# Two transformer layers on one core: the gating moved ahead of a residual sum, a projection moved into the next round, the next batch normalised early

## The chip, the cores and the metric

The kernel runs on one core of a Trainium2 chip. The metric is device microseconds of one execution; a lower time is better. All five engines are used: TensorE (PE in the profile, its weight loads PEld), VectorE (DVE), ScalarE (ACT), GpSimd (POOL) and SyncE (SP, which only issues DMAs here).

## The reference, cut to what matters

Four batches of 256 tokens with 256 features go through two layers. Each layer adds an attention and a feed-forward block, both fed by the same normalised input, to the residual stream:

```python
xn = layernorm(x);  x = x + L0_attn(xn) + L0_ffn(xn)     # softmax attention; gelu blocks chosen by a router
xn = layernorm(x);  x = x + L1_attn(xn) + L1_ffn(xn)     # linear attention in chunks of 128; 8 experts, top 2

# L1_attn, the part that the change moves
o    = lightning_attn(rotate(silu(xn @ Wq)), rotate(silu(xn @ Wk)), xn @ Wv)
gate = xn @ Wg1 @ Wg2
g    = o * sigmoid(gate)
g    = g * rsqrt(mean(g * g over 16 features of a head) + 1e-6) * norm_weight
L1_attn = g @ Wo
```

## The kernel before

Each engine has its own instruction list, written by hand; engines meet through semaphores only, and each runs its list strictly in order. A wait at the head of a list holds everything behind it on that engine.

The work is in rounds. Round b (`two_layers(b, more)`, b = 1, 2, 3; `more` is true for 1 and 2) runs the first layer of batch b beside the linear attention and the routing of the second layer of batch b-1. Before the rounds stands a prologue with the first layer of batch 0; after them comes a tail, in which 23 tiles of tokens go through their experts while the last batch's linear attention is finished. Functions named `a_` belong to the first layer, those named `b_` to the second.

Products of full precision are made of three matmuls (`mm3`, line 226): a high part (rounded by ACT) and a low part (the remainder, by DVE or POOL) of each operand. So each such product needs a transposition on TensorE (line 505), a copy on ACT for the high part (line 1021) and a subtraction for the low part (line 1302 on DVE, line 450 on POOL).

The parts of a round that the change touches, in the order of the kernel before:

- **Round's end on TensorE.** Transposition of the attention's output (`a_turn_cat`), three fills, transposition of the router's mask (`a_mask`), two fills, the first layer's projection (`a_project`), transposition of the second layer's attention output (`b_turn_back`, line 808), the start of the next batch's feed-forward (`a_start`: mask wait, products, two mask products (line 594), the first attention scores (line 620)), nine fills, transposition of the normalised batch (`b_turn`), transposition of the gated attention output (`b_turn_cat`), six fills, and its projection (`b_project`). A fill (line 499) is a 128x512 matmul whose result nobody reads.
- **Round's end on DVE.** Sigmoid of the gate and the expert weights (`b_sigmoid`, `b_weights`), the residual sum (`a_residual`, line 1401), statistics, gating (`b_gated`, lines 1592 to 1596), squares and their means (lines 1601 to 1607), the masked gelu (`a_masked`, line 1366), twelve steps of a reciprocal square root (`rsqrt`, lines 1231 to 1239), the normalised batch (`b_normed`, line 1296), the normalised gate (`b_gated_norm`, line 1614), low parts, the score maxima (line 1372), and the second layer's residual sum (`b_residual`, line 1623).
- **Round's start on TensorE.** The three products of the second layer's q, k and v (`b_product`), each followed by two heads of the first layer's scores, then the narrow products (`b_narrow`). Scores of a head wait for the maximum of the head two before it, since they share a PSUM bank.
- **ACT** turns q and k with Silu (`b_qkv`, lines 1077 and 1079) at the round's start; Silu, Gelu and Exp each need a load of the function table when they take turns. `h_hi[:, 1, :]` is used both by `b_project` and by the feed-forward's second block (`a_high(b, 1)`), so the latter waits for the projection (`out1`).
- **POOL** makes the low parts of the feed-forward (`hidden_low`), then rotates k (`rotate_k`, lines 437 to 444), then adds a bias, in that order.
- The next batch's normalisation (`a_normed`, line 1269) stands on DVE between the sixth and the seventh pair of score maxima.

Of the kernel before, what the change touches and what calls it, by code (L numbers as in the profile page):

```python
# [84 lines left out]
def build(nc, A, out):  # L85
    with ExitStack() as ctx:
# [405 lines left out]
        def _(pe):  # L492
# [109 lines left out]
            def a_start(b):  # L602

                pe.wait_ge(S["mask_t"], b + 1)
                a_hidden(b, 0)
                a_products(b, 1)
                a_products(b, 2)
                a_masks(b, 1)
                a_scores(b, 0)
# [286 lines left out]
            a_start(1)  # L896
            b_turn(0)
            weights(3, True)
# [3 lines left out]
            def two_layers(b, more):  # L902
# [3 lines left out]
                for pair, name in enumerate(("wq1", "wk1", "wv1"), 1):  # L906
                    b_product(b - 1, name)
                    a_scores(b, pair)
# [27 lines left out]
                if more:  # L936
                    fill(bank[3], 3)
                    a_mask(b + 1)
                    fill(bank[3], 2)
                else:  # L940
                    fill(bank[3], 6)
                a_project(b)
                b_turn_back(b - 1)
                if more:
                    a_start(b + 1)
                    fill(bank[7], 9)
                    b_turn(b)
                    b_turn_cat(b - 1)
                    fill(bank[5], 6)
                    b_project(b - 1)  # L950
# [63 lines left out]
        def _(act):  # L1014
# [60 lines left out]
            def b_qkv(b):  # L1075
                act.wait_ge(S["wq1_ps"], b + 1)
                act.activation(a1[:, 0:512], bank[6][:], ACT.Silu).then_inc(S["silu"], 1)
                act.wait_ge(S["wk1_ps"], b + 1)
                act.activation(a1[:, 512:1024], bank[7][:], ACT.Silu).then_inc(S["silu"], 1)
                copy(v1[:, :, 0:D], bank[5][:].rearrange("p (j d) -> p j d", j=NJ), "v1", ("wv1_ps", b + 1))  # L1080
# [77 lines left out]
            def two_layers(b, more):  # L1158
                b_qkv(b - 1)
# [17 lines left out]
                if more:  # L1177
                    b_turn(b)
                    b_project(b - 1)
                    act.wait_ge(S["out1"], b)  # L1180
                    a_high(b + 1, 1)
# [35 lines left out]
        def _(dve):  # L1217
# [455 lines left out]
            a_masked(1, 0)  # L1673
            rsqrt(NJ * H, NJ * H + NJ, 3)
            b_normed(0)
            low_part(t1_lo, bank[6][:], t1_hi, "t1_lo", "t1_hi", 1)
            a_masked(1, 1)
            a_score_maxima(1, 0)

            def two_layers(b, more):  # L1680


                for pair in range(1, 4):
                    a_score_maxima(b, pair)
# [8 lines left out]
                if more:  # L1693
# [179 lines left out]
```

## Time and profile before

| what | value |
|---|---|
| three timed runs | 410.44, 413.91 and 414.26 us; median 413.91 us |
| the profiled execution | 411.19 us, of which the span in the trace is 409.4 us |
| mean granted TensorE clock | 0.947 of full speed |
| busy share of the span | PE 81%, PEld 57%, DVE 63%, ACT 37%, POOL 27% |
| chain that ended last, by engine | PE 52%, DVE 25%, DMA 9%, issue 5%, ACT 4% |

Times in the trace are counted from the span's start, which lies 1.8 us (411.19 less 409.4) short of the execution's own time. The busy shares are averages over the prologue (to about 78 us), the three rounds (about 78 to 271 us) and the tail; what an edit is worth is read from the stretch in which it lies.

### The profile page before, as it was taken

To read this page: it belongs to the slowest core of one execution; us is meant where nothing else is said; L and a number is where in the kernel's file an instruction comes from. 1 tells how busy PE (TensorE), PEld (TensorE's weight loads), DVE (VectorE), ACT (ScalarE), POOL (GpSimd) and SP (SyncE) were. 2 spreads that over 40 slices of the span, in tenths; PEclk is the share of its full clock that TensorE was granted. 3 is DMA by queue.
4 is the path that set the end of the run, shared out by engine and by line. 5 is a ranking of instruction groups with operands and counts; after the bars stand their busy time and mean duration, and the time that the engine had idled before them with its cause. 6 is when DMAs were issued, how large, how long until landed. Compare 5 with 4: busy or idle time off the path is not lost.

```text
span 409.4 us, 6534 instructions
## 1 busy us (share of the span) xinstructions
PE 333.3 (81%) x2256; PEld 234.7 (57%) x2256; DVE 257.1 (63%) x691; ACT 149.7 (37%) x270; POOL 108.7 (27%) x122
## 2 busy tenths in 40 slices
PE   1854888779999989988989988988786799989920
PEld 0832563668773768873677872477552455656510
DVE  4688736378878797888787881678721344362316
ACT  2611337335356323546424345503141223333300
POOL 3574430017312015504011713002110111222220
PEclk9985999899999999999999998999998899999975
DMA  7970029699772300065300057070229321221025
GB/s 247 374 225 4 0 85 292 173 301 279 242 107 62 85 2 0 2 110 98 76 14 2 2 78 128 2 303 32 77 48 147 86 76 53 73 65 39 28 105 203
DMA packets 39936, 44.25 MB, mean 108 GB/s; under 512 B 8157, under 2 KB 36783, under 8 KB 39776
## 3 DMA queue, kind: packets, MB, share of 16 engines
q1 hardware_dynamic: 36592, 37.74, 36.1%
q0 software_dynamic: 2624, 5.96, 4.6%
q8 instruction: 19, 0.31, 0.3%
q10 hardware_dynamic: 688, 0.13, 0.3%
q14 instruction: 13, 0.11, 0.1%
HBM read 19.19 MB, written 15.64 MB: 85 GB/s over the span
## 4 chain that ended last, share of the span: by engine, by line
PE 52%; DVE 25%; DMA 9%; issue 5%; ACT 4%; SPq 4%; ACTq 1%; DVEq 0%; POOLq 0%
PE bank L226 17%; PE bank L839 10%; DVE nm L1372 4%; PE bank L857 4%; PE bank L792 3%; SPq L295 3%; PE bank L671 3%; DMA q_hat<-qk_sp 2%; PE bank L620 2%; PE bank L660 2%; PE bank L505 2%; DMA back<-xs_scratch 2%; DMA arena<-ys_scratch 2%; PE bank L778 2%; PE bank L499 2%
## 5 line engine op out<-in xcount | busy, mean ns | idle before, releaser
L450 POOL TENSOR_TENSOR h_lo<-arena,h_hi 128x512 fp32r<-128x512 f32 x16 | 20.5, 1281 | 115.9 <-ACT h_hi L1021 115.8
L1372 DVE TENSOR_REDUCE nm<-bank 128x2 f32<-128x512 f32 x64 | 40.6, 683 | 11.1 <-PE bank L620 10.9
L424 POOL DMA_INDIRECT ys_scratch<-q_hat,back x23 | 22.8, 990 | 82.9 <-ACT q_hat L1021 80.0
L226 PE MATMUL bank<-t_hi,w_hi 128*128 128x256 f32 x120 | 39.2, 327 | 6.7 <-ACT ex L1035 2.7
L1547 DVE TENSOR_TENSOR q_hat<-bank,q_hat 128x256 f32<-128x256 f32 x23 | 9.7, 424 | 54.8 <-ACT q_hat L1148 54.8
L1021 ACT ACTIVATE arena<-bank 128x512 f32<-128x512 f32 (+2 forms) x48 | 24.2, 506 | 33.1 <-PE bank L792 12.2
L226 PE MATMUL bank<-t_lo,w_hi 128*128 128x256 f32 x120 | 34.8, 290 | 0.0
L226 PE MATMUL bank<-t_hi,w_lo 128*128 128x256 f32 x120 | 34.4, 287 | 0.0
L1574 DVE TENSOR_TENSOR arena<-bank,c_decay 128x512 f32<-128x512 f32 x32 | 21.7, 688 | 15.4 <-PE bank L778 15.4
L226 PE MATMUL bank<-w_hi,h_hi 128*128 128x256 f32 x96 | 29.9, 311 | 0.8 <-DVE h_lo L1302 0.4
L499 PE MATMUL bank<-w_hi 128*128 128x512 f32 x112 | 30.4, 406 | 0.0
L226 PEld LDWEIGHTS bank<-t_hi,w_hi 128*128 128x128 f32 x120 | 24.0, 200 | 9.2 <-ACT ex L1035 3.6
L620 PE MATMUL bank<-k_hat,q_hat 96*128 96x256 bf16 x128 | 22.1, 284 | 8.0 <-DVE nm L1372 7.3
L226 PE MATMUL bank<-w_lo,h_hi 128*128 128x256 f32 x96 | 27.9, 291 | 0.0
L226 PE MATMUL bank<-w_hi,h_lo 128*128 128x256 f32 x96 | 27.8, 289 | 0.0
L660 PE MATMUL bank<-q_hat,k_hat 98*128 98x512 bf16 x64 | 23.3, 398 | 4.8 <-ACT ex L1058 2.2
L839 PE MATMUL bank<-ex,arena 128*128 x48 | 26.1, 671 | 1.3 <-ACT k_hat L1021 1.3
L1058 ACT ACTIVATE ex<-bank 128x512 f32<-128x512 f32 x36 | 20.3, 595 | 17.6 <-PE bank L660 17.4
L857 PE MATMUL bank<-ex,q_hat 128*128 x92 | 24.1, 385 | 0.8 <-ACT q_hat L1021 0.7
L226 PE MATMUL bank<-w_hi,t_hi 128*128 128x256 f32 (+2 forms) x80 | 22.5, 282 | 1.8 <-DVE t_lo L1302 1.8
L226 PEld LDWEIGHTS bank<-t_lo,w_hi 128*128 128x128 f32 x120 | 23.9, 199 | 0.3
L226 PEld LDWEIGHTS bank<-t_hi,w_lo 128*128 128x128 f32 x120 | 23.8, 198 | 0.0
(226 smaller groups left out, 797.2 us busy)
## 6 DMA issues: line engine op xcount, KB each, us to landing
xs_scratch<-q_hat SPq DMA_DIRECT2D x9, 1028.0 KB, 12.9
q_hat<-qk_sp SPq DMA_DIRECT2D x48, 128.0 KB, 3.6
ex<-in_experts SPq DMA_DIRECT2D x8, 768.0 KB, 10.9
k_hat<-qk_sp SPq DMA_DIRECT2D x24, 128.0 KB, 3.6
arena<-xs_scratch SPq DMA_DIRECT2D x23, 128.0 KB, 2.0
ex<-in_w SPq DMA_DIRECT2D x2, 1024.0 KB, 7.4
arena<-ys_scratch SPq DMA_DIRECT2D x4, 512.0 KB, 5.9
c_decay<-in_c_decay POOLq DMA_DIRECT2D x1, 1024.0 KB, 7.0
```

The costliest lines, as they stand in the source:

```text
L226: ins = pe.matmul(dst, lhs[a], rhs[b], start=first and i == 0, stop=last and i == 2, skip_group_check=True)
L424: pool.indirect_dma_start(ys_dram, bass.IndirectOffsetOnAxis(ap=back[:, k:k + 1], axis=0), y_sb[k % 2], None, bounds_check=2 * NTOK - 1, o ...
L450: pool.tensor_tensor(out=h_lo[:, i % 2, :], in0=hm[i % 2], in1=h_hi[:, i % 2, :].bitcast(F32), op=ALU.subtract).then_inc(S["h_lo"], 1)
L499: pe.matmul(dst[:, :], w_hi[:, 0:P], w_hi[:, 0:512], start=True, stop=True)
L620: last = pe.matmul(bank[3 * (h % 2)][:, j * T:(j + 1) * T], q_hat[0:KS, slot(h), j * P:(j + 1) * P], k_hat[0:KS, h // HPG, :], start=True, ...
L660: pe.matmul(bank[3 * (n % 2)][:, :], k_hat[0:KM, g, kt * P:(kt + 1) * P], q_hat[0:KM].rearrange("p (h g) t -> p h g t", g=G)[:, 2 * quarte ...
L839: last = pe.matmul(made[k % 2][:, :], xs_t[k % 2][:, c * P:(c + 1) * P], ex[:, bass.ds(at + 2 * c * D, 2 * D)], start=c == 0, stop=c == NC ...
L857: last = pe.matmul(bank[4][:, 0:D], g_t[k % 2][:, c * P:(c + 1) * P], ex[:, bass.ds(at + (4 + c) * D, D)], start=c == 0, stop=c == NC - 1)
L1021: act.activation(dst, src, cp).then_inc(S[done], 1)
L1058: act.activation(ring[n % 7], bank[3 * (n % 2)][:], ACT.Exp, scale=1.0 / HD).then_inc(S["probs"], 1)
L1372: dve.tensor_reduce(nm[:, :, slot(h):slot(h) + 1], bank[3 * (h % 2)][:].rearrange("p (j t) -> p j t", j=NJ), AX.X, ALU.max).then_inc(S["ma ...
L1574: tt(ring1[n % 3].rearrange("p (h t) -> p h t", h=4), bank[5 + n % 2][:].rearrange("p (h t) -> p h t", h=4), consts["decay"][:, four * 4:( ...
```

## The change

On TensorE `b_turn_cat` and `b_project` leave the round's end and stand in the next round, between the products of q, k and v; the product of v then waits for the second layer's residual sum (`x2`), since both use bank 5. `b_turn_back` goes ahead of the first layer's projection. The first products of `a_start` no longer wait for the mask, its second mask product goes behind `b_turn`, and the fills of a round go from 20 to 10 (of the last round from 6 to 3); two are added in the prologue. On ACT the high part of the gated output and the wait for `out1` go between and behind the Silus of the next round, and the first Silu gets a second wait (`og`). On DVE the sigmoid and the expert weights go ahead of the rotation of the next batch, the gating ahead of the first layer's residual sum, the normalised batch ahead of the masked gelu, the next batch's normalisation and the second layer's residual sum to the start of the next round. No operation of DVE, ACT or POOL is added or removed, and no DMA is touched.

```diff
 def a_start(b):                                   # TensorE
+    a_products(b, 0)
     pe.wait_ge(S["mask_t"], b + 1)
-    a_hidden(b, 0)
+    a_masks(b, 0)
     a_products(b, 1)
     a_products(b, 2)
-    a_masks(b, 1)
     a_scores(b, 0)
...
     a_start(1)
+    fill(bank[7], 2)
     b_turn(0)
+    a_masks(1, 1)
...
 def two_layers(b, more):                          # TensorE
     b_ready(b - 1)
-    for pair, name in enumerate(("wq1", "wk1", "wv1"), 1):
-        b_product(b - 1, name)
-        a_scores(b, pair)
+    b_product(b - 1, "wq1")
+    if b >= 2:
+        b_turn_cat(b - 2, bank[5])
+    a_scores(b, 1)
+    b_product(b - 1, "wk1")
+    if b >= 2:
+        b_project(b - 2)
+    a_scores(b, 2)
+    if b >= 2:
+        pe.wait_ge(S["x2"], b - 1)
+    b_product(b - 1, "wv1")
+    a_scores(b, 3)
...
     a_turn_cat(b)
-    if more:
-        fill(bank[3], 3)
-        a_mask(b + 1)
-        fill(bank[3], 2)
-    else:
-        fill(bank[3], 6)
-    a_project(b)
     b_turn_back(b - 1)
     if more:
+        a_mask(b + 1)
+    else:
+        fill(bank[3], 3)
+    a_project(b)
+    if more:
         a_start(b + 1)
-        fill(bank[7], 9)
+        fill(bank[7], 5)
         b_turn(b)
-        b_turn_cat(b - 1)
-        fill(bank[5], 6)
-        b_project(b - 1)
+        a_masks(b + 1, 1)
+        fill(bank[7], 5)
...
-def b_qkv(b):                                     # ScalarE
+def b_qkv(b, beside=None):
     act.wait_ge(S["wq1_ps"], b + 1)
+    if beside is not None:
+        act.wait_ge(S["og"], beside + 1)
     act.activation(a1[:, 0:512], bank[6][:], ACT.Silu).then_inc(S["silu"], 1)
+    if beside is not None:
+        b_project(beside, bank[5])
     act.wait_ge(S["wk1_ps"], b + 1)
     act.activation(a1[:, 512:1024], bank[7][:], ACT.Silu).then_inc(S["silu"], 1)
+    if beside is not None:
+        act.wait_ge(S["out1"], beside + 1)
+        a_high(b + 1, 1)
...
 def two_layers(b, more):                          # VectorE
-    for pair in range(1, 4):
-        a_score_maxima(b, pair)
+    a_score_maxima(b, 1)
+    if more:
+        a_normed(b + 1)
+    if b >= 2:
+        b_residual(b - 2)
+    a_score_maxima(b, 2)
+    a_score_maxima(b, 3)
...
     a_score_maxima(b, 5)
-    if more:
-        a_normed(b + 1)
     a_score_maxima(b, 6)
...
     b_state(b - 1)
+    b_sigmoid(b - 1)
+    b_weights(b - 1)
     if more:
         a_rope(b + 1)
...
-    b_sigmoid(b - 1)
-    b_weights(b - 1)
+    if more:
+        b_gated(b - 1)
     a_residual(b)
     dve.wait_ge(S["x1"], b + 1)
     b_statistics(b)
     b_variance(b)
     if more:
-        b_gated(b - 1)
         b_squares(b - 1)
         b_mean_squares(b - 1)
-        a_masked(b + 1, 0)
         rsqrt(0, NJ * H + NJ, b + 3)
         b_normed(b)
+        a_masked(b + 1, 0)
+        low_part(t1_lo, bank[6][:], t1_hi, "t1_lo", "t1_hi", b + 1)
         b_gated_norm(b - 1)
+        a_score_maxima(b + 1, 0)
         a_masked(b + 1, 1)
-        low_part(t1_lo, bank[6][:], t1_hi, "t1_lo", "t1_hi", b + 1)
-        b_low_cat(b - 1)
-        a_score_maxima(b + 1, 0)
-        b_residual(b - 1)
+        b_low_cat(b - 1, bank[5])
```

In the prologue the masked gelu of batch 1 goes behind `b_normed(0)` in the same way, and its second half behind the first score maxima.

## Rows read from the trace of the kernel before

**Rows 1.** The chain that ended last, end of round 1: start us, us, what

```profile
143.17 0.42 DVE arena L1592
...
144.42 0.70 DVE arena L1601
...
146.08 0.69 DVE arena L1366
...
147.56 1.29 DVE rs L1238
...
151.27 1.26 PE bank L505 x8
...
154.03 3.07 PE bank L226 x24
```

**Rows 2.** Timeline of TensorE, same stretch: start us, us, instruction, tile, shapes, count

```profile
140.89 1.04 PE L808 MATMUL bank<-c_ident_f,arena 128*128 128x128 f32 x8
...
141.69 0.36 PE L226 MATMUL bank<-t_hi,w_hi 128*128 128x256 f32 x1
...
148.01 0.39 PE L594 MATMUL bank<-ex,narrow 16*128 16x256 bf16 x2
...
148.32 0.61 PE L620 MATMUL bank<-k_hat,q_hat 96*128 96x256 bf16 x4
...
148.69 2.33 PE L499 MATMUL bank<-w_hi 128*128 128x512 f32 x9
...
155.52 0.28 PE L226 MATMUL bank<-w_hi,t_hi 128*128 128x256 f32 x1
```

**Rows 3.** Timeline of POOL, same stretch

```profile
147.52 1.27 POOL L450 TENSOR_TENSOR h_lo<-arena,h_hi 128x512 fp32r<-128x512 f32 x1 [21.88 <-ACT h_hi L1021]
```

**Rows 4.** Timeline of DVE, same stretch

```profile
139.16 0.42 DVE L1580 TENSOR_SCALAR arena<-arena 128x512 f32<-128x512 f32 x1
...
140.35 0.16 DVE L1514 TENSOR_TENSOR cws<-cws 128x2 f32<-128x2 f32 x1
...
147.33 0.19 DVE L1237 TENSOR_TENSOR rs<-rs 128x34 f32<-128x34 f32 x1
...
150.48 0.73 DVE L1296 TENSOR_SCALAR ex<-x_all,mv,rs 128x256 f32<-128x256 f32 x2
...
152.60 0.69 DVE L1302 TENSOR_TENSOR t_lo<-bank,t_hi 128x512 fp32r<-128x512 f32 x1 [0.18 <-ACT t_hi L1021]
...
155.72 0.69 DVE L1623 TENSOR_TENSOR x_all<-bank,x_all 128x512 f32<-128x512 f32 x1 [0.64 <-PE bank L226]
```

**Rows 5.** Timeline of ACT at the start of round 2: table load and first Silu

```profile
156.38 1.28 ACT L1077 ACT_TABLE_LOAD   x1
157.67 0.60 ACT L1077 ACTIVATE arena<-bank 128x512 f32<-128x512 f32 x1
```

**Rows 6.** Timelines of DVE and TensorE at the last score maxima of round 2

```profile
171.72 1.31 DVE L1269 TENSOR_SCALAR ex<-x_all,mv,rstd 128x256 f32<-128x256 f32 x2
172.94 2.47 DVE L1372 TENSOR_REDUCE nm<-bank 128x2 f32<-128x512 f32 x4
...
174.28 0.39 PE L620 MATMUL bank<-k_hat,q_hat 96*128 96x256 bf16 x2 [0.21 <-DVE nm L1372]
```

**Rows 7.** Timeline of DVE in round 2, the first instruction of the rotation

```profile
185.67 0.48 DVE L1324 SCALAR_TENSOR_TENSOR ex<-bank,c_bqk,ex 128x256 f32<-128x256 f32 x1 [1.45 <-PE bank L226]
```

**Rows 8.** Timelines in round 2: POOL's rotation of k, DVE's, and TensorE behind them

```profile
162.93 2.38 DVE L1411 TENSOR_TENSOR arena<-arena,c_sin 128x256 f32<-128x256 f32 x2
...
164.24 0.79 POOL L444 TENSOR_TENSOR arena<-arena,c_decay_k 128x256 f32<-128x256 f32 x1
...
170.53 1.04 PE L505 MATMUL bank<-c_ident_f,arena 128*128 128x128 f32 x8
```

**Rows 9.** Two stretches: length, busy us per engine (instructions), granted clock, DMA share, GB/s

```profile
80.00:82.00 2.00, 2.00 (x12) 2.00 (x11) 0.77 (x3) 0.00 (x0) 0.00 (x0) 0.50 1.05 285
...
137.00:156.00 19.00, 17.58 (x122) 14.03 (x119) 16.46 (x59) 6.11 (x10) 1.27 (x1) 1.00 0.09 25
```

More of the change, by code:

```diff
@@ L1158, in two_layers @@
             def two_layers(b, more):
-                b_qkv(b - 1)
+                b_qkv(b - 1, b - 2 if b >= 2 else None)
                 a_ffn(b, 2)
@@ L1178, in two_layers @@
                     b_turn(b)
-                    b_project(b - 1)
-                    act.wait_ge(S["out1"], b)
-                    a_high(b + 1, 1)
             for b in range(1, B - 1):
@@ L1672, in _ @@
             b_variance(0)
-            a_masked(1, 0)
             rsqrt(NJ * H, NJ * H + NJ, 3)
             b_normed(0)
+            a_masked(1, 0)
             low_part(t1_lo, bank[6][:], t1_hi, "t1_lo", "t1_hi", 1)
+            a_score_maxima(1, 0)
             a_masked(1, 1)
-            a_score_maxima(1, 0)
             def two_layers(b, more):
-                for pair in range(1, 4):
-                    a_score_maxima(b, pair)
+                a_score_maxima(b, 1)
[5 more added lines that the diff above has]
+                a_score_maxima(b, 3)
                 b_rotate(b - 1)
```

## The prediction

> **What bounds the kernel now.** I read the chain that ended last first, to see which engine is late in which stretch, then the timelines of the engines across one round's end, then the windows for TensorE's clock. Over the whole span PE leads the chain, but the change lies at the ends of rounds 1 and 2, and there the chain runs on DVE: gating, squares, masked gelu, roots [rows 1]. Then the transpositions begin at 151.27, and the projection with the first product of the next round follows at 154.03 [rows 1]; the first product itself starts at 155.52 [rows 2]. While DVE works, PE runs nine fills [rows 2], so its busy share there says nothing. One step of the roots shows a length that is not its own: it runs 1.29 us from 147.56 [rows 1], its neighbour of the same shape 0.19 [rows 4], and POOL works on `h_lo` from 147.52 for 1.27 [rows 3]. So 1.29 - 0.19 = 1.10 us of DVE's chain is a collision with POOL. Round 2 ends in the same pattern, so I work out one end and count it twice; round 3 keeps its order but for fills, which I take as nothing, between -0.2 and +0.2.
>
> **DVE's way to the normalised batch.** Three pieces leave it. The gating, 144.42 - 143.17 = 1.25 [rows 1], goes to where DVE waits for the first layer's projection; its input is the transposition `b_turn_back`, moved ahead for that. The masked gelu, 0.69 [rows 1], goes behind. With it the trigger of POOL's `h_lo` comes later, so the 1.10 of the collision goes too. The normalised batch was ready at 150.48 + 0.73 = 151.21 [rows 4]; now 151.21 - 1.25 - 0.69 - 1.10 = 148.17. The sigmoid and the expert weights, 140.35 + 0.16 - 139.16 = 1.35 [rows 4], make room for the gating; they go into the 1.45 us that DVE idles ahead of the rotation [rows 7]. They cost nothing while that idle time lasts, and up to 1.35 a round without it.
>
> **PE's way there is later, and decides.** The eight transpositions at 140.89 leave the place between projection and `a_start`, so the first products move from 141.69 to 140.89 [rows 2], 0.80 earlier; ahead of the projection they replace five fills, which I take as even. The second mask product leaves, 148.32 - 148.01 = 0.31 [rows 2]. The scores thus start at 148.32 - 0.80 - 0.31 = 147.21, and fills 0.37 later (148.69 - 148.32). Nine fills take 2.33, so 0.26 each [rows 2]; five take 1.30. `b_turn` starts at 147.21 + 0.37 + 1.30 = 148.88: 0.7 after DVE is ready, but 151.27 - 148.88 = 2.39 earlier than before. From its start to the end of `t_lo` it was 152.60 + 0.69 - 151.27 = 2.02 [rows 1, 4], so the first product of the next round starts at about 148.88 + 2.02 + 0.10 = 151.0 where it was 155.52 [rows 2]: 4.5 us earlier. The mask product and five fills in between take 0.40 + 0.31 + 1.30 = 2.0, just as long, so here PE and DVE tie.
>
> **What comes back in the next round.** Four transpositions at half of the 0.80 that eight held [rows 2] cost 0.40. The projection costs 155.52 - 154.03 = 1.49 [rows 1, 2]. The wait of the v product for the residual sum is new: DVE starts the sum at 155.72, 0.20 after PE has issued the projection, and takes 0.69 [rows 2, 4]; with 0.10 for the way back that is 0.99, of which two heads of scores hide 0.37, so 0.62. Behind this wait on PE stand the v product and two heads of scores, and behind these DVE's maxima and ACT's copy of v. Sum 2.51; with 0.1 for a restart after a wait 2.6. A round's end so gains 4.5 - 2.6 = 1.9.
>
> The new waits on ACT and DVE must not be late. ACT's first Silu also waits for the normalised gate, ready on DVE at about 151.0 + 0.7 = 151.7; the product that it waits for anyway ends at about 152.7. The table load took 1.28 and began 1.29 before its Silu, ahead of the Silu's own wait [rows 5]. I take it to start at the latest when the gate is there, so to be done at 153.0; Silu (0.60) and a copy of like length, DVE's low part (0.69) and three handovers of 0.05 then end at 155.0. PE comes to the projection at 151.0 + 1.5 + 0.4 + 0.4 + 1.5 = 154.8. Slack is -0.2: between 0 and 0.2 lost, in the 0.1 above. Behind ACT's wait for `out1` stand the block's high part, v and the Gelu; they have until the narrow products.
>
> **The early normalisation.** It takes 172.94 - 171.72 = 1.22 from DVE between the maxima [rows 6] and goes where DVE has spare time. But PE's second pair of scores waited only from its own work to 174.28, 0.21 idle [rows 6]; with fills and a transposition right behind, I count 0.25 a round, between 0.1 (PE's own order binds) and 1.22.
>
> **The prologue.** Two fills more, 0.52, one mask product less, 0.31: +0.2, since PE's order decides there too.
>
> **Sum.** 2 x 1.9 + 2 x 0.25 - 0.2 = 4.1 us. Against the profiled execution 411.19 - 4.1 = 407.1. That execution lies low: of the four shown, 410.44, 411.19, 413.91 and 414.26 us, the middle is 412.55, and the median of the three timed runs is 413.91. I forecast from the middle: 412.55 - 4.1 = 408.5. Some 1% (4.1 us) is about what a measurement of this kernel can tell from no change, so the forecast lies on that border.
>
> **Rivals.**
>
> *A. The handover to the projection becomes the wait.* If the table load stands behind the Silu's product, it starts at 152.7 and Silu, copy and low part end at 156.0: PE idles 1.2, and a round's end gains 0.8. Total 4.1 - 2 x 1.1 = 1.9, time 410.6. For: one engine hands to the next three times, with no spare. Against: the load began without waiting [rows 5]. The Trainium skill, page "ScalarE: Activation LUTs", section "What ACT_TABLE_LOAD costs", puts a drain of 1.38 us behind each load, 2.66 in all. By that the Silu would come 1.4 later and the total be some 1.6 us, as in A; the trace shows the Silu 1.29 after the load's start [rows 5], which leaves no room for it.
>
> *B. POOL's port.* POOL now makes the second `h_lo` only after `out1`, so its rotation of k comes later by about 0.7 against PE's order: `out1` to rotation 0.6 + 1.3 of copying, `out1` to narrow products 2.7, so 0.7 ahead of them where it was 1.4. PE's own need is at 170.53, POOL ends at 165.03 [rows 8]: 5.5 of slack. But DVE rotates q beside it, and its pair took 2.38 there [rows 8] where other reads of SBUF take their own time. The bias that follows can now meet DVE's sum of the rotation, and the maxima stand behind that. Price: between 0 and 1.3 (one POOL instruction, as the 1.27 of rows 3) a round; at 1.3 on the path the total is 1.5 us, time 411.0. The Trainium skill, page "SBUF — State Buffer", section "Who interferes with whom", says that the second of two such instructions is blocked until the first ends; the 1.29 beside 1.27 [rows 1, 3] bears that out, and by it the shift would cost whole instructions, not shares.
>
> *C. The slower side: TensorE's clock.* After waits in the prologue the granted clock was 0.50 from 80 to 82 [rows 9], the lower of its two levels, 1.2 GHz. From 137 to 156 it was 1.00, 2.4 GHz, with PE busy for 17.58 of 19 us [rows 9], helped by fills, of which 20 in each of two rounds go down to 10. At half the clock a group of twelve products, 1.49 at the upper level, takes up to twice that, so up to 1.5 more. Eight such groups lie between the projection and the narrow products at each of two round ends. A fall that takes in three groups in all, 4.5 us, cancels the gain; three at each end, 9.0 in all, give 412.55 - 4.1 + 9.0 = 417.5. Against it: the new order has no longer waits than before (two for the gelus, 0.6 each, stood there too), and at 137 to 156 these cost no clock.
>
> *D. More than forecast.* Were the early normalisation worth its full 1.22, the gain is 6.0 and the time 406.5.
>
> **How the numbers follow.** Forecast (gain 3 to 5.5) 0.47; A 0.15; B 0.15; C 0.09; D 0.08; 0.06 for a new order that does nothing measurable. The range reaches from D's 406.5 to B's 411.0, with 1.7 more on either side, since the four executions lie up to 2.1 from their middle: 404.8 to 412.7. Faster by over 1%: somewhat over half of the forecast's cases, with D, and none of A or B except by the runs' own spread: 0.42. Slower by over 1%: 0.08. Within: 0.50.
>
> **What would show it.** In the changed profile: the gating on DVE ahead of the residual sum, with no gap lost at the latter; root steps all near 0.2; `b_turn` some 2.4 earlier after the residual sum, right behind the fills; the first product some 10 us after the residual sum where it was 14.4; an idle of some 0.6 on PE ahead of the v product; no idle ahead of the projection (A: 1.2); DVE's first maxima behind the narrow products on time (B: 1.3 late); granted clock 1.00 through both round ends (C). The prediction would be made wrong above all by a wait that I count as hidden: the idle ahead of DVE's rotation shrinking below 1.35, or the residual sum standing behind a late maximum.

## The result, and the profile after

The changed kernel takes 407.8 us (median of 4 runs, 405.79 to 409.36) where the kernel before, run beside it, takes 414.09 (410.44 to 415.48): a ratio of 0.9873, 95% interval 0.9824 to 0.9921. The forecast was 408.5. The profiled execution of the changed kernel took 409.36 us with a span of 406.9; that of before 411.19 with 409.4.

The spans differ by 2.5 us only, so the two profiles have to be compared stretch by stretch. The marks are instructions that both kernels share: the first transposition of `a_turn_back` (L682), which comes shortly before a round's end, and the first product of `b_gate` (L737), which follows the next round's narrow products. Between them lies everything that the change touches at a round's end. First the timeline of TensorE before at these marks:

```profile
134.05 1.09 PE L682 MATMUL bank<-c_ident_f,arena 128*128 128x128 f32 x8
...
165.22 1.12 PE L737 MATMUL bank<-narrow,arena 16*128 16x256 f32 x4
...
198.94 1.09 PE L682 MATMUL bank<-c_ident_f,arena 128*128 128x128 f32 x8
...
230.47 1.13 PE L737 MATMUL bank<-narrow,arena 16*128 16x256 f32 x4
```

and the same of the changed kernel:

```profile
137.16 1.09 PE L682 MATMUL bank<-c_ident_f,arena 128*128 128x128 f32 x8
...
166.42 1.13 PE L737 MATMUL bank<-narrow,arena 16*128 16x256 f32 x4
...
199.49 1.09 PE L682 MATMUL bank<-c_ident_f,arena 128*128 128x128 f32 x8
...
228.72 1.13 PE L737 MATMUL bank<-narrow,arena 16*128 16x256 f32 x4
```

The stretch at the end of round 1 goes from 165.22 - 134.05 = 31.17 to 166.42 - 137.16 = 29.26 us, that of round 2 from 31.53 to 29.23. These two numbers are called "the stretches" below; in the two profiles with the old order at a round's end (before and clock_fills, below) they agree within 0.02 us, while the runs of the kernel before, beside the changed one, spread over 5 us.

Inside round 1's end, DVE in the changed kernel (timeline), to set beside [rows 1, 4]:

```profile
142.28 0.41 DVE L1604 TENSOR_TENSOR arena<-bank,arena 128x256 f32<-128x256 f32 x1
...
144.27 0.69 DVE L1413 TENSOR_TENSOR x_all<-bank,x_all 128x512 f32<-128x512 f32 x1 [0.79 <-PE bank L226]
...
148.83 0.20 DVE L1250 TENSOR_TENSOR rs<-rs 128x34 f32<-128x34 f32 x1
...
150.67 0.74 DVE L1308 TENSOR_SCALAR ex<-x_all,mv,rs 128x256 f32<-128x256 f32 x2
151.32 0.68 DVE L1378 TENSOR_TENSOR arena<-bank,arena 128x512 f32<-128x512 f32 x1
153.19 0.69 DVE L1314 TENSOR_TENSOR t_lo<-bank,t_hi 128x512 fp32r<-128x512 f32 x1 [1.18 <-ACT t_hi L1029]
153.80 0.80 DVE L1626 TENSOR_TENSOR arena<-arena,rs 128x512 f32<-128x512 f32 x1
...
157.70 1.28 DVE L1384 TENSOR_REDUCE nm<-bank 128x2 f32<-128x512 f32 x2
158.89 0.73 DVE L1281 TENSOR_SCALAR ex<-x_all,mv,rstd 128x256 f32<-128x256 f32 x2
159.62 0.69 DVE L1635 TENSOR_TENSOR x_all<-bank,x_all 128x512 f32<-128x512 f32 x1
```

The residual sum of the second layer (L1635) starts without idle time, directly behind two maxima and the early normalisation (L1281). The gating (L1604) is done ahead of the residual sum (L1413), which still waits 0.79 us for the projection: the gating costs nothing there. The masked gelu (L1378) stands behind the normalised batch (L1308). The step of the roots (the reciprocal square root) that took 1.29 beside POOL [rows 1, 3] takes 0.20, since POOL's `h_lo` now starts only behind the masked gelu:

```profile
152.75 1.29 POOL L450 TENSOR_TENSOR h_lo<-arena,h_hi 128x512 fp32r<-128x512 f32 x1 [24.00 <-ACT h_hi L1029]
```

TensorE in the same stretch and the start of round 2, to set beside [rows 2]:

```profile
150.52 1.38 PE L499 MATMUL bank<-w_hi 128*128 128x512 f32 x5
151.75 0.60 PE L505 MATMUL bank<-c_ident_f,ex 128*128 128x128 f32 x4
...
154.03 0.35 PE L226 MATMUL bank<-w_hi,t_hi 128*128 128x256 f32 x1
...
155.51 0.60 PE L505 MATMUL bank<-c_ident_f,arena 128*128 128x128 f32 x4
155.95 0.60 PE L620 MATMUL bank<-k_hat,q_hat 96*128 96x256 bf16 x4
156.31 0.36 PE L226 MATMUL bank<-w_hi,t_hi 128*128 128x256 f32 x1
...
157.93 0.35 PE L226 MATMUL bank<-w_hi,h_hi 128*128 128x256 f32 x1
...
159.43 0.61 PE L620 MATMUL bank<-k_hat,q_hat 96*128 96x256 bf16 x4
160.37 0.38 PE L226 MATMUL bank<-w_hi,t_hi 128*128 128x256 f32 x1 [0.33 <-DVE x_all L1635]
...
162.26 0.25 PE L226 MATMUL bank<-w_hi,t_hi 128*128 128x8 f32 x1
```

The first product of round 2 (154.03) comes 9.76 us after the residual sum's start. The gate's transposition (155.51) and the projection (157.93) now stand between the products; ahead of the v product (160.37) stands the wait for the residual sum. The narrow products begin at 162.26, 8.23 us after the first product. ACT, to set beside [rows 5]:

```profile
152.04 0.63 ACT L1029 ACTIVATE h_hi<-arena 128x512 fp32r<-128x512 f32 x1 [3.46 <-DVE arena L1378]
152.57 0.58 ACT L1029 ACTIVATE t_hi<-bank 128x512 fp32r<-128x512 f32 x1
154.67 1.28 ACT L1087 ACT_TABLE_LOAD   x1 [1.52 <-DVE arena L1626]
155.97 0.60 ACT L1087 ACTIVATE arena<-bank 128x512 f32<-128x512 f32 x1
```

The table load stands behind the gate's normalisation (L1626), as the prediction took it, and the Silu follows 1.30 after its start; the Trainium skill (page "ScalarE: Activation LUTs", section "What ACT_TABLE_LOAD costs") adds a drain of 1.38 us, for which this trace has no room between the two. The window of the changed kernel over this round end and the start of round 2 (length, PE busy, granted clock, DMA share, GB/s), to set beside [rows 9]; from 201 to 227, over the next, the clock is 1.00 as well:

```profile
139.00:165.00 26.00, 24.19 (x187) 1.00 0.10 28
```

### The profile page after: what moved, and what is told of

The parts are those of the page before. It is cut to its first block, busy times and chain, and to the rows that moved or that the text cites. A ratio compares the mean times of both kernels' runs of the same rounds, so it can differ in the third digit from the quotient of the medians.

```text
span 406.9 us, 6494 instructions
## 1 busy us (share of the span) xinstructions
PE 333.0 (82%) x2235; PEld 236.4 (58%) x2235; DVE 255.3 (63%) x691; ACT 149.3 (37%) x270; POOL 109.2 (27%) x122
## 4 chain that ended last, share of the span: by engine, by line
PE 59%; DVE 19%; DMA 8%; ACT 6%; issue 4%; SPq 2%; ACTq 1%; POOLq 0%; DVEq 0%
PE bank L226 21%; PE bank L839 10%; PE bank L857 4%; PE bank L671 4%; PE bank L660 4%; DVE nm L1384 3%; DMA q_hat<-ex 3%; PE bank L620 3%; PE bank L792 3%; PE bank L778 2%; DMA back<-xs_scratch 2%; DMA arena<-ys_scratch 2%; PE bank L830 1%; PE bank L499 1%; PE bank L505 1%
## 5 line engine op out<-in xcount | busy, mean ns | idle before, releaser
L450 POOL TENSOR_TENSOR h_lo<-arena,h_hi 128x512 fp32r<-128x512 f32 x16 | 21.7, 1354 | 117.1 <-ACT h_hi L1029 117.0
L226 PE MATMUL bank<-w_hi,h_hi 128*128 128x256 f32 x96 | 30.8, 321 | 1.3 <-DVE h_lo L1314 1.3
L839 PE MATMUL bank<-ex,arena 128*128 x48 | 27.3, 697 | 0.8 <-ACT k_hat L1029 0.7
L660 PE MATMUL bank<-q_hat,k_hat 98*128 98x512 bf16 x64 | 22.7, 387 | 4.9 <-ACT ex L1066 2.4
L499 PE MATMUL bank<-w_hi 128*128 128x512 f32 x91 | 25.7, 418 | 0.0
```

Source lines behind the costliest of these rows:

```text
L226: ins = pe.matmul(dst, lhs[a], rhs[b], start=first and i == 0, stop=last and i == 2, skip_group_check=True)
L450: pool.tensor_tensor(out=h_lo[:, i % 2, :], in0=hm[i % 2], in1=h_hi[:, i % 2, :].bitcast(F32), op=ALU.subtract).then_inc(S["h_lo"], 1)
L499: pe.matmul(dst[:, :], w_hi[:, 0:P], w_hi[:, 0:512], start=True, stop=True)
L660: pe.matmul(bank[3 * (n % 2)][:, :], k_hat[0:KM, g, kt * P:(kt + 1) * P], q_hat[0:KM].rearrange("p (h g) t -> p h g t", g=G)[:, 2 * quarte ...
L839: last = pe.matmul(made[k % 2][:, :], xs_t[k % 2][:, c * P:(c + 1) * P], ex[:, bass.ds(at + 2 * c * D, 2 * D)], start=c == 0, stop=c == NC ...
```

## The experiments

The table has the two stretches, the time from `b_gate` to the transposition of the maxima (L629) in rounds 1 and 2, round 3's attention (from its first score, L660, to L682), and the ratio to the kernel before, run beside it, with its 95% interval.

| kernel | stretches | b_gate to maxima | round 3's attention | ratio |
|---|---|---|---|---|
| before | 31.17, 31.53 | 10.69, 10.69 | 16.62 | 1 |
| changed | 29.26, 29.23 | 10.51, 10.52 | 15.31 | 0.9873 (0.9824 to 0.9921) |
| gating_only | 29.96, 29.95 | 10.69, 10.69 | 15.32 | 0.9893 (0.9857 to 0.9929) |
| projection_only | 31.61, 31.96 | 10.69, 10.69 | 15.31 | 1.0003 (0.9971 to 1.0035) |
| late_norm | 29.25, 29.24 | 10.68, 10.69 | 16.53 | 0.9887 (0.9835 to 0.9938) |
| masked_ahead | 30.41, 30.41 | 10.51, 10.51 | 15.31 | 0.9883 (0.9810 to 0.9955) |
| projection_kept | 28.81, 28.82 | 10.51, 10.51 | 15.31 | 0.9818 (0.9774 to 0.9862) |
| no_fills_ahead | 29.21, 29.20 | 10.50, 10.50 | 15.31 | 0.9830 (0.9764 to 0.9895) |
| early_table | 29.10, 29.10 | 10.53, 10.53 | 16.49 | 0.9898 (0.9824 to 0.9972) |
| together | 29.08, 29.08 | 10.51, 10.52 | 15.32 | 0.9798 (0.9753 to 0.9843) |
| together_handover | 27.94, 27.94 | 10.54, 10.53 | 18.76 | 0.9966 (0.9924 to 1.0007) |
| best | 27.50, 27.49 | 10.51, 10.50 | 15.31 | 0.9773 (0.9711 to 0.9834) |
| clock_fills | 31.19, 31.51 | 10.69, 10.69 | 15.31 | 0.9994 (0.9952 to 1.0037) |
| best_clock | 27.47, 27.47 | 10.51, 10.50 | 15.31 | 0.9698 (0.9635 to 0.9761) |

### gating_only: one part alone

```diff
 a_turn_cat(b)
-fill(bank[3], 3); a_mask(b + 1); fill(bank[3], 2)
-a_project(b)
 b_turn_back(b - 1)
+a_mask(b + 1)
+a_project(b)
...
+b_gated(b - 1)
 a_residual(b)
```

with sigmoid and weights ahead of the next batch's rotation, as in the change.

> The kernel before with the gating alone moved: transpositions of the second layer's output ahead of the projection (in the place of five fills), gating on DVE ahead of the residual sum, sigmoid and weights ahead of the decay. Measured over the stretch from the first transposition of a_turn_back to the first product of b_gate, which holds a round's end and the next one's start: 31.17 and 31.53 us before, 29.26 and 29.23 in the changed kernel. By my steps DVE's way gets 1.25 shorter and the collision with POOL stays (one step of the roots near 1.3), so both stretches are 1.0 to 1.25 shorter, 30.0 and 30.4, and the whole run 2.2 us faster than before. Rival (PE's own order of fills binds, so DVE's shorter way buys nothing): 31.1 and 31.5, no gain. Rival (the gating is the whole change): 29.3 in both, 4 us faster.

Measured 29.96 and 29.95: 1.21 shorter in round 1, as the 1.25 of the gating has it (DVE's way from the residual sum to the normalised batch goes from 10.05 to 8.84, 1.21 as well), and 1.58 in round 2. Round 2 gives 0.37 more because before it held a wait that the prediction had not looked for: there DVE stood idle 0.38 us ahead of the gating (timeline of before; the row names DVE itself as the releaser, so what held it is not shown):

```profile
208.40 0.42 DVE L1592 TENSOR_TENSOR arena<-bank,arena 128x256 f32<-128x256 f32 x1 [0.38 <-DVE rs L1288]
```

The run is faster by 0.7 to 1.4%. The first rival falls (PE's fills do not bind), and so does the last: the gating is over half of the gain, not all of it.

### projection_only: the other part alone

```diff
 b_product(b - 1, "wq1")
+if b >= 2: b_turn_cat(b - 2, bank[5])
 a_scores(b, 1)
 b_product(b - 1, "wk1")
+if b >= 2: b_project(b - 2)
...
 b_turn(b)
-b_turn_cat(b - 1)
-fill(bank[5], 6)
-b_project(b - 1)
+fill(bank[7], 5)
```

with ACT's and DVE's counterparts, the wait for the residual sum included.

> The kernel before with the second layer's projection alone moved into the next round; gating, masked gelu and normalisation stay where they were. By my steps the next round's first product starts 2.1 us earlier (low part ready at 153.3 instead of a start at 155.5) and 2.5 to 2.6 come back as four transpositions, projection and the wait for the residual sum: both stretches 0.4 to 0.5 LONGER than before, 31.6 and 32.0, the run 1 us slower than before, inside the noise. Rival (the moved projection is the gain, since PE no longer waits for gate and low part at the round's end): both stretches at least 1.2 shorter, near 30, the run 2.5 us faster or more. Rival (handover late, A): an idle of 1.2 us ahead of the projection, stretches 32.8 and more.

Measured 31.61 and 31.96, 0.44 and 0.43 longer, and a run equal to before. Both rivals fall. Taking the projection off the round's end frees 2.1 us there (the first product comes 19.39 us after L682, where it was 21.47), and the next round takes back 2.5 (8.06 from there to the narrow products, where it was 5.54).

### late_norm: the early normalisation undone

```diff
 a_score_maxima(b, 1)
-if more: a_normed(b + 1)
...
 a_score_maxima(b, 5)
+if more: a_normed(b + 1)
```

> The changed kernel with the next batch's normalisation back at its old place, between the maxima of pairs 5 and 6. The stretch from b_gate to a_maxima is 10.51 and 10.52 in the changed kernel, 10.69 in both rounds before. By my steps it returns to 10.7 (0.2 a round), while the residual sum, no longer behind the normalisation, starts up to 0.2 earlier, so the round's stretches stay at 29.0 to 29.3: the run is equal to the changed kernel within 0.4 us. Rival D (the normalisation is on the path in full): b_gate to a_maxima 11.7, the run 2.4 us slower than the changed kernel.

Measured 10.68 and 10.69 in the place of 10.51 and 10.52: the early normalisation is worth 0.17 to 0.18 a round there, and rival D falls. At the last maxima of round 2 DVE waits for PE's scores in the changed kernel, and no longer PE for DVE (timeline; before, [rows 6]):

```profile
175.15 1.29 DVE L1384 TENSOR_REDUCE nm<-bank 128x2 f32<-128x512 f32 x2 [0.83 <-PE bank L620]
```

### masked_ahead: the collision put back

```diff
 b_mean_squares(b - 1)
+a_masked(b + 1, 0)
 rsqrt(0, NJ * H + NJ, b + 3)
 b_normed(b)
-a_masked(b + 1, 0)
```

> The changed kernel with the first masked gelu back ahead of the roots. By my steps DVE's way gets 0.69 longer by the instruction and 1.1 longer by the collision of one root step with POOL's low part, which its completion triggers (one step near 1.3 again); of these 1.8 the changed kernel has 0.3 in hand between the normalised batch and b_turn, so both stretches grow by 1.4 to 1.5, from 29.2 to 30.7, the run 3 us slower than the changed kernel. Rival (the collision only moved to another step and costs the same wherever it is): growth by 0.4 at most, 29.6, with one slow step in either place.

Measured 30.41 twice, 1.15 and 1.18 longer; 1.4 to 1.5 were expected, 0.4 by the rival. So the expectation was too high by a quarter of a microsecond, and the rival falls. The collision is back; POOL and DVE in this kernel:

```profile
146.49 1.28 POOL L450 TENSOR_TENSOR h_lo<-arena,h_hi 128x512 fp32r<-128x512 f32 x1 [20.52 <-ACT h_hi L1029]
```

```profile
146.52 1.29 DVE L1250 TENSOR_TENSOR rs<-rs 128x34 f32<-128x34 f32 x1
...
149.46 0.74 DVE L1308 TENSOR_SCALAR ex<-x_all,mv,rs 128x256 f32<-128x256 f32 x2
...
151.57 0.69 DVE L1314 TENSOR_TENSOR t_lo<-bank,t_hi 128x512 fp32r<-128x512 f32 x1 [1.38 <-ACT t_hi L1029]
```

The normalised batch is ready 8.83 us after the residual sum's start (141.37 here) instead of 7.14, so DVE's way is 1.69 longer (1.79 expected). But the low part t_lo comes only 10.20 - 8.92 = 1.28 later, because in the changed kernel ACT copies the hidden layer's high part just ahead of the turned batch, and here it has done so long before.

**The parts add up.** Gating -1.21, masked gelu with collision -1.15, projection +0.44: -1.92 in round 1, where the whole change gives -1.91. In round 2: -1.58 - 1.18 + 0.43 = -2.33, the whole -2.30.

### projection_kept: the change without the projection's move

```diff
 b_turn(b)
 a_masks(b + 1, 1)
-fill(bank[7], 5)
+b_turn_cat(b - 1)
+fill(bank[5], 5)
+b_project(b - 1)
```

with ACT and DVE to match, and the gate normalised ahead of t_lo.

> The changed kernel with the second layer's projection (and its residual sum) kept at the round's end, as before; gating, masked gelu and early normalisation as changed. The projection's move alone made the kernel before 0.44 and 0.43 us a stretch longer. If the parts add up, keeping it makes both stretches 0.4 to 0.6 shorter than the changed kernel's 29.26 and 29.23, so 28.6 to 28.9, the run 1 us faster than the changed kernel. Rival (with a faster DVE the projection at the round's end becomes the wait, so the move pays only together with the rest): 29.8 or more, the run over 1 us slower than the changed kernel.

Measured 28.81 and 28.82, 0.45 and 0.41 shorter than the changed kernel. The move does not pay beside the rest either. (The other order of gate and t_lo was not tried by itself; the size agrees with the 0.44 and 0.43 of projection_only.)

### no_fills_ahead: the fills ahead of b_turn

```diff
 a_start(b + 1)
-fill(bank[7], 5)
 b_turn(b)
```

> The changed kernel without the five fills ahead of b_turn. By my steps PE could begin b_turn 0.3 us earlier, when the normalised batch is ready; but ACT then still copies the high part of the hidden layer for 0.63 us ahead of its copy of the turned batch, so at most 0.3 comes through: both stretches 28.9 to 29.25, clock 1.00. Rival C (the clock gate): the idle of some 0.9 us ahead of b_turn takes the granted clock to 0.50 for some groups of products, both stretches 1.5 us longer or more, 30.7.

Measured 29.21 and 29.20. PE now idles 0.68 us and `b_turn` starts at 151.45; the marks of this profile lie 0.01 from those of the changed kernel, where it is 151.75. ACT's copy t_hi starts at 152.57 in both, behind its copy of the high part, and the first product comes at 154.02 and 154.03:

```profile
151.45 0.66 PE L505 MATMUL bank<-c_ident_f,ex 128*128 128x128 f32 x4 [0.68 <-DVE ex L1307]
...
154.02 0.36 PE L226 MATMUL bank<-w_hi,t_hi 128*128 128x256 f32 x1 [0.21 <-DVE t_lo L1313]
```

```profile
152.57 0.58 ACT L1028 ACTIVATE t_hi<-bank 128x512 fp32r<-128x512 f32 x1
```

The granted clock stays at 1.00 from 140 to 156. Rival C falls for this place even without these fills.

### early_table: rival A

```diff
 b_turn(b)
+act.activation(warm[:], ident_f[0:1, 0:1], ACT.Silu)
```

on ACT, on one element, so that the table is loaded before the gate is ready.

> The changed kernel with a Silu of one element on ACT behind its copy of the turned batch, so that the table load is done before the gate is normalised (it begins some 1.4 us earlier). By my steps gate's Silu, copy and low part end 0.7 to 1.3 us earlier, but PE comes to the projection only some 0.1 us before it finds them ready as it is: both stretches 0.0 to 0.2 shorter, 29.0 to 29.25. Rival A (the handover behind the table load is the wait): 0.7 or more shorter in each, 28.5.

Measured 29.10 twice, 0.16 and 0.13 shorter. The load runs at 151.73, and the gate's Silu, which now waits only for its product, starts 1.06 us after ACT went idle:

```profile
151.73 1.28 ACT L1196 ACT_TABLE_LOAD   x1
...
154.29 0.60 ACT L1088 ACTIVATE arena<-bank 128x512 f32<-128x512 f32 x1 [1.06 <-PE bank L227]
```

So the load behind the gate costs 0.15 a round, and rival A, which put 1.1 on it, falls. The whole run shows no gain over the changed kernel; at the end stands what its transfers cost it.

### together: three steps more at a round's end

```diff
 b_gated(b - 1)
+b_squares(b - 1); b_mean_squares(b - 1)
 a_residual(b)
...
-fill(bank[7], 5)
 b_turn(b)
...
-a_high(b + 1, 0); b_turn(b)
+b_turn(b); a_high(b + 1, 0)
```

> The changed kernel with three more steps at a round's end: squares and mean squares on DVE ahead of the residual sum (where DVE idles 0.79 us), no fills ahead of b_turn, and ACT's copy of the hidden layer's high part behind that of the turned batch. By my reading DVE's way to the normalised batch gets 1.6 shorter and the residual sum 0.8 later, and ACT's copy gives 0.3 to 0.6: both stretches 1.1 to 1.4 shorter than 29.2, 27.8 to 28.1, the run 2.5 us faster than the changed kernel. Rival (PE's own order, three groups of products with two gelus between, ends last once DVE is faster): 28.9 to 29.2, no gain. Rival C (the clock falls without fills): 30.5 or more.

This expectation failed: 29.08 twice, only 0.15 to 0.18 shorter. The first product does come 1.15 us earlier (15.72 us after L682 instead of 16.87), but 0.98 of it is gone at the narrow products. DVE, POOL and PE in this kernel:

```profile
150.44 1.79 DVE L1624 TENSOR_TENSOR arena<-arena,rs 128x512 f32<-128x512 f32 x1
```

```profile
150.41 1.28 POOL L450 TENSOR_TENSOR h_lo<-arena,h_hi 128x512 fp32r<-128x512 f32 x1 [23.84 <-ACT h_hi L1028]
```

```profile
155.56 0.36 PE L226 MATMUL bank<-w_hi,h_hi 128*128 128x256 f32 x1 [0.26 <-DVE h_lo L1312]
```

The gate's normalisation took 0.80 in the changed kernel and takes 1.79 here: POOL's low part, which the earlier copy on ACT sets off, begins 0.03 ahead of it. Behind it on DVE stand the maxima that the next scores wait for, and on ACT the Silu.

### together_handover: that collision taken away

```diff
 b_turn(b)
+act.activation(warm[:], ident_f[0:1, 0:1], ACT.Silu)
+act.wait_ge(S["og"], b)
 a_high(b + 1, 0)
```

> The run called together, with ACT's copy of the hidden layer's high part (which sets off POOL's low part) held back until the gate is normalised, and the table loaded early by a Silu of one element. In together the first product came 1.15 us earlier than in the changed kernel, but 0.98 of it was lost up to the narrow products: the normalisation of the gate took 1.79 us beside POOL's low part instead of 0.80, and behind it stand DVE's maxima and ACT's Silu. If that collision is the cause, the normalisation takes 0.7 to 0.8 again, no idle of 0.26 stands ahead of the projection, and the stretches fall from 29.08 to 28.1 to 28.4. Rival (PE's order of products ends last, the collision is beside the path): 29.0 to 29.1 as before.

Measured 27.94 twice, 1.14 shorter than together and a little below what was expected. The normalisation is back at 0.68, POOL works behind it, and PE has no idle time ahead of the projection:

```profile
155.32 0.68 DVE L1628 TENSOR_TENSOR arena<-arena,rs 128x512 f32<-128x512 f32 x1
```

```profile
156.80 1.28 POOL L451 TENSOR_TENSOR h_lo<-arena,h_hi 128x512 fp32r<-128x512 f32 x1 [29.00 <-ACT h_hi L1029]
```

The run also loads the table early, which gave 0.15 in early_table; the other 1.0 is put down to the collision by subtraction. The run as a whole is slower than together; the end tells the part of this that is known.

### best: what the parts point to

projection_kept, with squares ahead of the residual sum and:

```diff
 a_start(b + 1)
-fill(bank[7], 5)
 b_turn(b)
-a_masks(b + 1, 1); b_turn_cat(b - 1); fill(bank[5], 5)
+b_turn_cat(b - 1); a_masks(b + 1, 1); fill(bank[5], 4)
...
-a_masked(b + 1, 0); b_gated_norm(b - 1)
+b_gated_norm(b - 1); a_masked(b + 1, 0)
...
-a_high(b + 1, 0); b_turn(b); b_project(b - 1)
+b_turn(b); b_project(b - 1); a_high(b + 1, 0)
```

> The changed kernel with the projection kept at the round's end (28.81 and 28.82 us a stretch), squares ahead of the residual sum, no fills ahead of b_turn, the gate's transposition right behind b_turn, the gate normalised ahead of the masked gelu, and the copy of the hidden layer's high part behind that of the gate, so that POOL starts after the gate's normalisation. By my reading the normalised batch is ready 0.8 us earlier, the low part of the gate 1.2 us earlier: stretches 27.5 to 28.0, the run 2 us faster than projection_kept. Rival (PE's own order up to the scores ends last): 28.3 to 28.5, since b_turn can start only 0.5 earlier without its fills. Rival (the late high part makes the feed-forward products wait in the next round): 28.8 or more.

Measured 27.50 and 27.49, the lower end of what was expected, and a median of 403.08 us. From the projection to the narrow products the chain now runs on PE but for the two gelus on ACT; both transpositions (eight in all, L505) follow the scores at once, and the products start 2.7 us after the transpositions' start:

```profile
147.66 1.19 PE bank L505 x8
...
150.36 3.08 PE bank L226 x24
```

### clock_fills and best_clock: the falls of the clock outside the change

Three fills ahead of pair 4 (counted from 0) of the first batch's scores and one ahead of each of the next three, four at the end of attend(0), four around a_mask(1) (14 in all; the expectation's "nine" is a miscount), and

```diff
-fill(bank[0], 7)
+fill(bank[0], 10)
```

in round 3's wait for the DMA; once on the kernel before, once on best.

> The kernel before with nine fills of PE more in the prologue (three ahead of scores of pair 4 of the first batch, one ahead of each of the pairs 5 to 7, four ahead of the last values of attend(0), four around a_mask(1)) and three more in round 3's wait for the DMA, all where PE idles; the changed parts stay as before. The profiles so far show the granted clock at 0.50 in a stretch near 50 to 56 in six of nine, near 80 to 84 in eight of nine, and near 250 in three of nine. If the idle time brings that about, the three stretches at 0.50 are gone, the round-0 end takes 25.5 instead of 26.9 us and round 3's attend 15.3 every time; the round-end stretches stay at 31.2 and 31.5; the run is 2 to 4 us faster than before and its times lie closer together. Rival (the fall has nothing to do with PE's idle time there): stretches at 0.50 as often as before, no gain, or a loss of up to 1 us by the fills.

> The run called best with the fills of clock_fills as well. If both theories hold the gains add: 2 to 4 us less than best. If the clock's falls have nothing to do with idle time: equal to best within 1 us, or up to 1 us slower.

clock_fills gained nothing. Of the ten profiles taken ahead of these runs, eight show the fall near 50 to 56 (the expectation has six of nine), eight the one near 80 and three the one near 250; that of before has the last two. All three were absent in clock_fills's profile, but the clock fell elsewhere, and one transfer in round 2 took 7.53 us where the profile of before has 4.92 for its like, which held up DVE and then PE. The end of round 0 took 26.99 us, not 25.5. Windows, and the transfer in the chain of waits:

```profile
90.00:92.00 2.00, 1.49 (x9) 1.52 (x10) 2.00 (x4) 0.99 (x2) 0.30 (x1) 0.74 1.10 252
...
200.00:202.00 2.00, 2.00 (x29) 1.25 (x31) 1.32 (x3) 0.84 (x2) 0.00 (x0) 0.55 0.04 12
```

```profile
186.74 7.53 DMA q_hat<-qk_sp
```

best_clock's ratio is the lowest, but its interval overlaps that of best, so what the fills give there stays open. Both beat the kernel before, with medians of 403.08 and 400.65 us. In the stretches best is 3.7 and 4.0 us a round end shorter than before and 1.75 shorter than the changed kernel; in the whole run its interval still overlaps that of the changed kernel, and best_clock's does not.

## Why the prediction was right

**The round's end (forecast 4.5 earlier).** From the projection's first product to the first product of the next round it was 155.52 - 139.39 = 16.13 us and is 154.03 - 142.51 = 11.52: 4.61. `b_turn` starts 7.48 us after the residual sum's start where it was 151.27 - 141.16 = 10.11, so 2.63 earlier (2.39 forecast), right behind the five fills, and the first product 9.76 after it (some 10 forecast, 14.4 before). gating_only and masked_ahead bear out the two sizes on DVE one by one: 1.21 for 1.25, 1.69 for 1.79.

One step held only in part: that PE's way decides. `b_turn` does start behind PE's fills, but only 0.34 us after DVE is ready (151.75 less 150.67 + 0.74), where 0.7 was forecast. And no_fills_ahead starts it 0.30 earlier without bringing the first product forward. What decides there is ACT, which the prediction passed over: the masked gelu, now behind the normalised batch, sets off the copy `h_hi` (152.04), and the copy `t_hi` stands behind it. So from `b_turn` to the first product it is 2.28 us, where 2.12 was forecast.

**What comes back (forecast 2.6).** From the first product to the narrow ones it was 5.54 and is 8.23: 2.69. Of this the gate's transposition takes 155.95 - 155.51 = 0.44 (0.40), the projection 159.43 - 157.93 = 1.50 (1.49), and the wait for the residual sum 0.58 (0.62): a pair of scores hands on 0.36 after its start otherwise (155.95 to 156.31), here 0.94 after it (159.43 to 160.37). The stall ahead of the projection is about 0.13; between 0 and 0.2 was forecast and covered by the 0.1 for a restart. The prediction shows no row for its handovers of 0.05 and 0.10; in the changed kernel they take 0.04 (`t_hi` to `t_lo`), 0.06 (the residual sum to the v product) and 0.15 (`t_lo` to the first product).

**A round end in all.** 1.9 was forecast; 1.91 and 2.30 were measured. The 0.4 more in round 2 is the 0.38 of idle time that DVE had there ahead of the gating, and that the prediction's "the same pattern" passed over.

**The early normalisation** gave 0.18 and 0.17 where 0.25 was forecast. **The prologue** was forecast 0.2 longer; from L682 to L737 it went from 26.96 to 26.84, so nothing. **The sigmoid and the weights** are hidden as forecast: the idle time ahead of the rotation went from 1.45 [rows 7] to 0.40, and was not used up (timeline of the changed kernel):

```profile
186.71 0.48 DVE L1336 SCALAR_TENSOR_TENSOR ex<-bank,c_bqk,ex 128x256 f32<-128x256 f32 x1 [0.40 <-PE bank L226]
```

**The sum.** 4.1 us were forecast. The stretches give 1.91 + 2.30 = 4.21, the normalisation 0.35, the prologue 0.12: 4.7. Two attentions that the prediction did not count got 0.16 and 0.49 shorter, 0.65 together. late_norm has 16.94 in the place of the changed kernel's 16.73 in round 2's attention and 16.80 in the place of 16.66 in round 1's, so part of this looks like a late effect of the early normalisation; the rest was not taken apart. That makes 5.3 us; the ratio of 0.9873 gives 5.3 us of 414.09 as well, with an interval of 3.3 to 7.3. That the forecast time of 408.5 lies within 0.7 of the 407.8 is in part luck: the gain was forecast too small, and the time that it was taken from, 412.55, lies 1.5 below the 414.09 of before in this comparison.

**The term that was wrong** is round 3, forecast as nothing between -0.2 and +0.2. Its attention with the wait ahead of it took 6.34 + 16.62 us before and 5.97 + 15.31 in the changed kernel, 1.68 less. This is not the change's. The windows of TensorE before (length, PE busy, granted clock, DMA share, GB/s)

```profile
250.00:252.00 2.00, 2.00 (x9) 0.50 1.11 161
```

against those of the changed kernel at the same work

```profile
248.00:250.00 2.00, 1.76 (x11) 1.00 1.11 153
```

show the clock at its lower level (1.2 GHz) in one and at its upper (2.4 GHz) in the other. Ahead of it PE waited 0.84 us for a transfer before and 0.49 in the changed kernel, but this wait does not tell the two cases apart: from the maxima to the attention it is 6.34 in before, and 6.31, 6.33 and 6.36 in gating_only, projection_only and best, which have 15.3. In the table 15.31 stands with old and new orders alike (clock_fills has the old one), and 16.5 to 16.6 with both too: a fall that hits some executions, whatever the order at the round's end. The profiled run of the changed kernel had its own loss of this kind, at 0.50 from 52 to 58 in the prologue, and reached the first score of attend(0) 3.63 us later than before (63.15 for 59.52). From L682 of round 0 to L737 behind round 3 it takes 7.06 less, and its tail behind that 0.93 more; so the spans differ by 2.5 only.

**The rivals.** A: the handover with its table load is there, but costs 0.15 a round, not 1.1 (early_table). B: POOL's rotation starts 0.69 us ahead of the narrow products where it was 1.37, as this rival had it, and POOL and DVE do meet later in round 2: on DVE the first step of the rotation took 1.24 us (0.68 before) and its sum 1.55 (1.16 before). But DVE waits for PE behind it, 0.79, and PE loses nothing. Where the like of B does decide is in together: 1.0 us a round for one pair of instructions. The Trainium skill, page "SBUF — State Buffer", section "Who interferes with whom", says that a DVE instruction with two inputs in SBUF contends with one of POOL that reads SBUF, and one with at most one such input, outside what the page calls the 2-port perf modes, does not. The rows agree: root steps (1.29 for 0.20) and the gate's normalisation (1.79 for 0.80) are held, while t_lo, which reads PSUM and SBUF, took its 0.69 beside POOL's `h_lo` at 152.75. C: the clock stayed at 1.00 at both round ends, with fewer fills and with none ahead of `b_turn`. D: 0.18 a round, not 1.22.

So the round ends came out as forecast, and the change holds one part that works against it: the projection's move costs 0.44 a round. The prediction priced what the move takes back (2.6) but never set it against what the move frees; the expectation of projection_only did (2.1), from the same steps. The loss lay hidden in a sum that came out positive by the other parts.

## What to carry to other kernels

Price each part of a change by itself, also where the sum is positive: what a move frees at the end of one round is to be set against each instruction, wait and handover that it adds to the next. Before an instruction is moved earlier, see what its completion sets off on another engine (here on POOL), and beside which instruction (here one of DVE's) that will land. Where whole runs spread over 1%, measure between two marks on the engine that leads the chain; the parts of this change add up there to within 0.03 us.

## What was not expected of the hardware

The clock falls where nothing was changed. Besides the stretch near 30 to 42, which every profile has, TensorE was at its lower level near 52 to 56 in the prologue in 9 of the 14 profiles, near 80 to 84 in 10, and near 250 in 4. PE had idle time ahead of the fall near 250, but about as much where none came: it was busy for 7.04 of the 10 us ahead of 250 in before, and for 7.34 of the 10 us ahead of 248 in the changed kernel. More fills did not make the kernel before faster either; what decides between the two outcomes stays open.

The transfers of the maxima (`q_hat<-ex`, 8 KB) took a median of 4.3 to 4.5 us from issue to landing in twelve of the kernels, and 5.2 and 5.1 in early_table and together_handover. Both hold one tile of 4 bytes more, placed ahead of the buffers that the transfers use, and both run a Silu early. The Silu does not bring it about: in early_table the transfer of round 1 took 5.19 us at 113.82 (4.53 in the changed kernel), and the first early Silu runs at 153.03. That the tile does is not shown: no run places it elsewhere, and best_clock, without it, has 5.06 in round 1 too, though 4.54 in round 2. The longer transfers cost these two kernels some 0.6 us a round in the wait ahead of the attention (6.49 and 6.45 in round 2, where the changed kernel has 5.82). In early_table that outweighs the 0.3 that its stretches gain. In together_handover it is one reason among others: its ratio lies 0.017 above that of together, some 7 us, of which most stays open. In together_handover's profile the clock fell in round 1's and round 3's attention as well (18.20 and 18.76 us instead of 16.66 and 15.31).
